# Counting repeated edges by shifted compares of one resident key table instead of a window of keys for each group

## The chip, the cores and the metric

The kernel runs on one core of a Trainium2 chip. The metric is the device time of one execution in microseconds (us). PE is the tensor engine, DVE the vector engine, ACT the scalar engine, POOL the GpSimd engine and SP the engine that only issues transfers. A name such as L951 is line 951 of the kernel before.

## The reference

Two layers of message passing over a graph with 3125 nodes and 103125 edges, the edges sorted by `dst`; every feature has 64 columns.

```python
h = relu(layernorm(x))
# layer 0, edges -> nodes
m = concat([edge_attr_64, h[src], h[dst]]);  m = relu(m @ We1 + be1);  m = relu(m @ We2 + be2)
agg = segment_sum(m @ We3 + be3, dst)
g = concat([h, agg]); g = relu(g @ Wn1 + bn1); g = relu(g @ Wn2 + bn2); x = x + g @ Wn3 + bn3
# layer 1, nodes <- nodes
h = relu(layernorm(x))
q = softmax(h[src] @ u - h[dst] @ u + c)          # 8 heads
y = sum over m of segment_sum(q[:, m] * h[dst] * edge_weight, src) @ w[m]
x = x + y + b
```

In layer 1 the sum goes over `src`, but the edges lie in the order of `dst`. The kernel uses that the graph is symmetric: for each edge it looks up the weights of the reverse edge by a key, `dst * 4096 + src`, in the list of keys of a node, and divides by how many edges share the key. At the end a proof is computed: the number of equal keys found in layer 1 must be `E + 2 * (number of pairs of edges with equal keys)`. That number of pairs is what the changed code counts, in layer 0. Where the proof fails, a slower path computes layer 1 again; with these inputs it doesn't.

## The kernel before

Each engine has its own program; semaphores join them. Edges go in 275 groups of 375 (`GE`), three blocks of 125 partitions (`TG` = 3, `P` = 125). Four groups (`RB`) are in flight: most tiles have four buffers, `j` is the buffer and `t` the turn. `over_groups` writes the first eight groups out, then loops over turns 2 to 67 with four groups each, then writes the last groups out. `back(step, t, j, k)` calls a step for the group `k` places behind.

The start (0 to 82 us): layer norm of `x`, indices turned to columns, tables `table_src` (SP, L407) and `table_dst_parts` (three bf16 parts of a table, made by DVE in L991 and L994 and written by SP in L432), and keys: DVE computes `key_raw` (L903), `key_own` (L905, the key of each edge in the layout of a group) and `key_back` (L907); ACT copies the keys beside the weights (L702, L704), converts them to integers (L703) and writes `keys_and_weights` and `keys` to HBM with four transfers on its own queue (L706 to L710). Before its first load SP waits for the table and for the keys (L435).

The first pass (layer 0, L415 to L435 and the `_w` functions), for group g:
- SP loads the edge features into `X` (L415), the `dst` values into `KBT` (L419), a window of keys into `HK` (L424: for each edge the 64 keys that follow its own), and 48 rows of the table into `BW` (L429). Each load waits until the buffer's last reader is through; `HK` waits for L971 of group g - 4.
- ACT copies three columns of `src` into `slot_s` (L713, for group g + 4), and POOL issues three indirect gathers from `table_src` into `X` (L563), which need them.
- DVE compares `KBT` with the window's nodes: `OT` (L951). PE fills time with `filler` products (L1311), transposes `X` (L1319), multiplies (L1328, L1329, then L1337, each behind an ACT copy, L718, L724, L729), and sums the group's edges into its window of 16 nodes (L1347) with `OE` (L956). DVE adds that to `sT` (L965).
- For the pairs DVE compares the group's `HK` with `key_own`, three instructions of 125x64 (L971), and sums their 192 columns into three columns of `pairs` (L977).

On DVE the order in a step for group g is: L951 of g, L971 of g - 2, L956 of g - 2, L977 of g - 2, L965 of g - 3.

Between the passes PE computes the nodes' layers and DVE the degree sums (L1019 to L1034, the sum over `pairs` among them, L1022), from which POOL gathers the lists of keys (L631) into `sm`. The second pass (layer 1, from L571) gathers rows of node values and lists into `G`.

`G` is used in the second pass only. Before, the buffers `KB`, `S`, `SL` and `C` of the slower path are cut out of it.

## Time and profile before

| | us |
|---|---|
| median of three runs | 2379.73 |
| lowest, highest | 2379.11, 2381.61 |
| the profiled execution | 2381.61 |
| its span in the trace | 2379.8 |
| PE, DVE, ACT, POOL busy | 1681.6, 1423.2, 556.3, 1625.9 |

The profile is of one execution. Busy times are from the trace; the span runs from the first instruction to the last, and the profiled execution's own time is 1.8 us longer. PE's busy time holds the filler products, which compute nothing (375.1 us, L1311). POOL's is nearly all gathers: 825 in the first pass (789.6 us) and 825 in the second (795.6 us).

### The profile page before, as it was taken

Reading aid. Unit: us, or ns where it says so; the run is one execution under the profiler, and the core shown is the slowest. Engines: PE = TensorE matmul, PEld = TensorE weight load, DVE = VectorE, ACT = ScalarE, POOL = GpSimd, SP = SyncE. Lnnn points to the kernel's source line nnn. Section 1 sums busy time; section 2 is a strip of 40 time slices with the busy share of each in tenths; the row PEclk is TensorE's granted clock in tenths of the full one; section 3 lists DMA queues with packets and bytes.
Section 4 is the critical chain, followed back from the end, with each engine's and each line's share of the span. In section 5 each row is a group of like instructions: output and inputs, shape, how many; then the busy total and the mean of one; then the engine's idle time right before and its main releaser. Section 6 shows DMA issues by size and latency. Waiting matters only on the chain.

```text
span 2379.8 us, 53485 instructions
## 1 busy us (share of the span) xinstructions
PE 1681.6 (71%) x9991; PEld 1176.9 (49%) x9991; DVE 1423.2 (60%) x6162; ACT 556.3 (23%) x1978; POOL 1625.9 (68%) x1700
## 2 busy tenths in 40 slices
PE   4698898988998898889845555555555555555654
PEld 3365555555555555556434444444444444444544
DVE  5344444444444444443358888888888888888885
ACT  2233333333333333332111111111111111111110
POOL 2677777777777777774446767676676766767673
PEclk7789999899989989998555555555555555555555
DMA  2544444444444444442243333333333333333332
GB/s 64 114 99 101 97 94 101 97 96 101 95 98 98 98 96 101 97 98 59 51 89 91 92 90 92 90 94 90 91 94 90 94 90 92 92 89 94 90 94 56
DMA packets 373832, 216.97 MB, mean 91 GB/s; under 512 B 303455, under 2 KB 347006, under 8 KB 373806
## 3 DMA queue, kind: packets, MB, share of 16 engines
q0 software_dynamic: 66800, 113.26, 21.3%
q1 hardware_dynamic: 305322, 102.18, 18.7%
q10 hardware_dynamic: 1684, 1.24, 0.2%
q8 instruction: 9, 0.15, 0.0%
q14 instruction: 17, 0.14, 0.0%
HBM read 209.80 MB, written 6.69 MB: 91 GB/s over the span
## 4 chain that ended last, share of the span: by engine, by line
DVE 30%; issue 25%; POOL 17%; PE 14%; DMA 6%; DVEq 6%; ACT 0%; POOLq 0%; SPq 0%; ACTq 0%
POOL X L563 17%; DVE EQW L1106 4%; DMA X<-table_src,slot_s 3%; DVE EQW L1112 3%; DVE OT L951 3%; PE bank L1328 3%; PE bank L1311 2%; DVE EX L1152 2%; DVEq L1171 2%; DVE r L1144 2%; DVE r L1148 2%; DVE r L1139 2%; PE bank L1337 2%; DVE OE L1157 2%; DVE sT L1173 2%
## 5 line engine op out<-in xcount | busy, mean ns | idle before, releaser
L571 POOL DMA_INDIRECT G<-table_node_and_list,slot_s x825 | 795.6, 964 | 379.7 <-issue 210.7
L563 POOL DMA_INDIRECT X<-table_src,slot_s x825 | 789.6, 957 | 301.3 <-issue 281.9
L1446 PE MATMUL bank<-Q,G 125*64 125x128 f32 x1650 | 415.1, 424 | 180.5 <-DVE Q L1165 180.4
L1446 PEld LDWEIGHTS bank<-Q,G 125*64 125x64 f32 x1650 | 313.8, 221 | 193.5 <-issue 125.0
L1311 PE MATMUL bank<-filler 128*128 128x384 bf16 x1100 | 375.1, 341 | 2.8 <-issue 2.8
L965 DVE TENSOR_TENSOR sT<-sT,bank 65x16 f32 x275 | 46.2, 168 | 548.3 <-PE bank L1347 518.2
L1457 PE MATMUL bank<-R,w_z 65*64 65x64 f32 x1104 | 133.8, 316 | 278.1 <-DVE sT L1173 278.1
L951 DVE TENSOR_SCALAR OT<-KBT,base_p 48x375 bf16<-48x375 int32 x550 | 233.4, 424 | 97.6 <-DMA KBT<-in_dst 42.4
L1457 PEld LDWEIGHTS bank<-R,w_z 65*64 65x64 f32 x1104 | 122.9, 224 | 282.3 <-issue 281.0
L1328 PE MATMUL bank<-XT,w_ex 128*64 128x375 f32 x550 | 250.6, 540 | 0.0
L1319 PE MATMUL bank<-ident,X 125*128 125x125 f32 x825 | 146.6, 289 | 135.0 <-DMA X<-table_src,slot_s 102.7
L1337 PEld LDWEIGHTS bank<-w,H 65*125 65x125 f32 x1650 | 230.9, 199 | 0.0
L1337 PE MATMUL bank<-w,H 65*125 65x64 f32 x1650 | 220.6, 272 | 0.0
L718 ACT COPY XT<-bank 128x375 f32<-128x375 f32 x275 | 129.9, 472 | 365.5 <-PE bank L1319 354.3
L786 ACT ACTIVATE EX<-L 125x24 f32<-125x24 f32 x275 | 61.1, 222 | 630.6 <-DVE L L1130 630.6
L713 ACT COPY slot_s<-src_i 125x3 int32 (+1 forms) x558 | 108.4, 195 | 383.0 <-PE bank L1446 367.3
L1319 PEld LDWEIGHTS bank<-ident,X 125*128 125x128 f32 x825 | 96.3, 146 | 179.0 <-issue 127.3
L1438 PEld LDWEIGHTS bank<-UW,OT 48*125 48x125 bf16 x825 | 106.0, 207 | 151.9 <-DVE OT L951 107.7
L724 ACT ACTIVATE H<-bank 64x375 f32<-64x375 f32 x275 | 131.3, 477 | 189.9 <-PE bank L1329 186.9
L1438 PE MATMUL bank<-UW,OT 48*125 48x8 bf16 x825 | 129.9, 249 | 53.0 <-DVE OT L951 29.9
L1165 DVE TENSOR_TENSOR Q<-OE,EX 125x384 f32<-125x384 f32 x275 | 155.0, 564 | 15.4
L1116 DVE TENSOR_REDUCE found<-EQW 125x384 f32 (+1 forms) x275 | 152.1, 553 | 14.2
(168 smaller groups left out, 2051.1 us busy)
## 6 DMA issues: line engine op xcount, KB each, us to landing
KBT<-in_dst SPq DMA_DIRECT2D x550, 70.3 KB, 2.1
X<-in_edge_attr SPq DMA_DIRECT2D x275, 93.8 KB
HK<-keys SPq DMA_DIRECT2D x275, 93.8 KB
X<-table_src,slot_s POOLq DMA_INDIRECT x825
G<-table_node_and_list,slot_s POOLq DMA_INDIRECT x825
BW<-table_dst_parts SPq DMA_DIRECT2D x275, 6.0 KB
UW<-table_logit_src_parts SPq DMA_DIRECT2D x275, 0.8 KB
table_node_and_list<-sm SPq DMA_DIRECT2D x1, 1562.5 KB
```

The lines of the kernel that those rows point to most:

```text
L563: pool.indirect_dma_start(X[:, j, q, D:2 * D], None, tA, bass.IndirectOffsetOnAxis(ap=slot_s[:, j, q:q + 1], axis=0)).then_inc(gat_a[0][j] ...
L571: pool.indirect_dma_start(G[:, j, q, :], None, tH, bass.IndirectOffsetOnAxis(ap=slot_s[:, j, q:q + 1], axis=0)).then_inc(g_gather[j], 16)
L951: dve.tensor_scalar(OT[:, j, :], KBT[:, j, :], base_p[:, bass.ds(RB * t + j, 1)], None, ALU.is_equal).then_inc((f_OT, u_OT)[l], 1)
L1116: dve.tensor_reduce(found[:, bass.ds((RB * t + j) * TG, TG), :], EQW[:], AX_X, ALU.add).then_inc(u_found, 1)
L1165: dve.tensor_tensor(Q[:, j % 2], OE[:, j].unsqueeze(2).to_broadcast([P, TG, M, WG]), EX[:, j].unsqueeze(3).to_broadcast([P, TG, M, WG]), A ...
L1311: pe.matmul(to[:, 0:384], filler[:, 0:128], filler[:], start=True, stop=True)
L1319: last = pe.transpose(bank[j % 2][:, q * P:(q + 1) * P], X[0:P, j, q, :], ident[0:P, 0:P])
L1328: pe.matmul(bank[2 + j % 2][0:D, 0:GE], w_ex[:], XT[:, j, :], start=True, stop=False)
L1337: last = pe.matmul(bank[4 + j % 2][0:P, q * D:(q + 1) * D], H1[:, j, q * P:(q + 1) * P], w2[:], start=True, stop=True)
L1438: last = pe.matmul(bank[4 + j % 2][0:P, q * M:(q + 1) * M], OT[:, j, q * P:(q + 1) * P], UW[:, j, :], start=True, stop=True)
L1446: last = pe.matmul(bank[2 + j % 2][0:D, 0:WM], G[0:P, j, q, 0:D], Q[:, j % 2, q].rearrange("p m n -> p (m n)"), start=(q == 0), stop=(q == ...
L1457: last = pe.matmul(bank[6][0:D, 0:RB * WG], w_z[:, m, :], R[:, m].rearrange("c j n -> c (j n)"), start=(m == 0), stop=(m == M - 1))
```

## The change

The number of pairs is counted in another way. Instead of 64 following keys for each edge of a group (`HK`), the keys lie in SBUF once, as `KS`: partition p holds the keys 825p to 825p + 890, that is its 825 edges and the 66 that follow. In turn t of the loop (2 to 67) one instruction compares the 825 keys with those t - 1 places further on, and one reduction sums the result into one column of `pairs`. That makes 66 shifts (`SHIFTS`); the 64-key window made 64.

- DVE: L971 and L977 go; in the loop, at j = 1, `same_keys` stands behind L951 and `count_same` behind L956. `key_own` (L905) goes. `pairs` has 67 columns. The first eight groups are written out by hand, so that a wait for `keys_in` can stand ahead of the loop.
- SP: the load of `HK` with its wait for DVE goes, and the wait for `keys_out` (L435).
- ACT: the copy to integers (L703) goes, keys are written as fp32; after the step of the fifth group two loads of `KS` are issued on ACT's queue.
- Memory: `KS` and the result `KQ` lie in `sm`. `KB`, `S`, `SL` and `C` get their own space.

```diff
-        tK = nc.dram_tensor("keys", (E + LL,), I32, kind="Internal").ap()
+        tK = nc.dram_tensor("keys", (E + EP,), F32, kind="Internal").ap()
...
+        KS = smf[0:P, 0:EP + SHIFTS]
+        KQ = smf[0:P, EP + SHIFTS:2 * EP + SHIFTS]
...
-                    done(sp, f_same, t, j, RB)
-                    sp.sem_inc(sp_go, 1)
-                    keys = tK[bass.ds(g * GE + 1, GE + LL - 1)]
-                    sp.dma_start(HK[:, j], bass.AP(keys.tensor, keys.offset, [[1, P], [P, TG], [1, LL]])
-                                 ).then_inc(hk_load[j], 16)
...
-                sp.wait_ge(keys_out, 64)
...
-                act.copy(key_int, key_raw)
...
+                if isinstance(t, int) and (t, j) == (1, 0):
+
+                    act.wait_ge(keys_out, 64)
+                    act.dma_start(KS[:, 0:EP], tK[0:E].rearrange("(p i) -> p i", p=P)).then_inc(keys_in, 16)
+                    act.dma_start(KS[:, EP:], tK[EP:EP + E].rearrange("(p i) -> p i", p=P)[:, 0:SHIFTS]
+                                  ).then_inc(keys_in, 16)
...
-            win(dve.scalar_tensor_tensor(out=key_own[:], in0=dst_f[:], scalar=KEY, in1=src_f[:], op0=ALU.mult,
-                                         op1=ALU.add))
...
+            def same_keys(t):
+
+                dve.tensor_tensor(KQ, KS[:, 0:EP], KS[:, bass.ds(t - 1, EP)], ALU.is_equal).then_inc(f_KQ, 1)
+
+            def count_same(t):
+                dve.wait_ge(f_KQ, t - 1)
+                dve.tensor_reduce(pairs[:, bass.ds(t - 1, 1)], KQ, AX_X, ALU.add)
...
-                back(same_next, t, j, 2)
+                if not isinstance(t, int) and j == 1:
+                    same_keys(t)
                 back(window_e, t, j, 2)
-                back(count_same, t, j, 2)
+                if not isinstance(t, int) and j == 1:
+                    count_same(t)
...
+                for s in range(2 * RB):
+                    body0w(s // RB, s % RB)
+                dve.wait_ge(keys_in, 32)
+                with dve.Fori(2, TURNS) as t:
```

On DVE, in the loop of the first pass, the group with j = 1 reads before:

```order
L951 TENSOR_SCALAR OT<-KBT,base_p 48x375
L971 ISA
L971 TENSOR_SCALAR same<-HK,key_own 125x64
L971 ISA
L971 TENSOR_SCALAR same<-HK,key_own 125x64
L971 ISA
L971 TENSOR_SCALAR same<-HK,key_own 125x64
L956 REGISTER_ALU
L956 TENSOR_TENSOR OE<-iota_g,rel_g 125x48
```

and the changed kernel, in its own line numbers (L943 is L951 of before, L948 is L956, L957 is L965):

```order
L943 TENSOR_SCALAR OT<-KBT,base_p 48x375
L961 REGISTER_ALU
L961 TENSOR_TENSOR sm<-sm 125x825
L948 ISA
L948 TENSOR_TENSOR OE<-iota_g,rel_g 125x48
L965 REGISTER_ALU
L965 TENSOR_REDUCE pairs<-sm 125x1
L955 ISA
L955 TENSOR_LOAD first_of
```

In the other three groups of a turn nothing stands between L943 and L948, nor between L948 and the register load L955. The load of `first_of` and the add L965 stood behind L977 before.

On ACT, at the fifth group's step, the changed kernel reads (L707 is L718 of before, L702 is L713, L713 is L724 and L718 is L729):

```order
L707 COPY XT<-bank 128x375
L702 COPY slot_s<-src_i 125x3
L713 ACTIVATE H<-bank 64x375
L718 ACTIVATE H<-bank 125x3x64
L728 DMA sm<-keys 125x825
L729 DMA sm<-keys 125x66
L707 COPY XT<-bank 128x375
L702 COPY slot_s<-src_i 125x3
```

Before, L718 of the sixth group followed L729 at once; now two loads stand ahead of it and of the slots of the tenth group.

## Rows read from the trace of the kernel before

**Rows 1.** Busy us of PE, PEld, DVE, ACT, POOL by stretch; PE clock, DMA share, GB/s

```profile
120.00:1080.00 960.00, 857.73 (x5595) 527.56 (x5594) 398.95 (x1784) 349.40 (x1017) 728.07 (x762) 0.95 0.47 98
1120.00:1200.00 80.00, 68.20 (x219) 42.01 (x217) 21.92 (x50) 13.36 (x28) 26.37 (x26) 0.52 0.21 48
1225.00:2340.00 1115.00, 636.94 (x3499) 523.04 (x3500) 911.37 (x4041) 148.38 (x809) 776.46 (x806) 0.51 0.37 92
```

**Rows 2.** The page's costliest groups (L563), then its durations and POOL's waits ahead of it

```profile
L563 POOL DMA_INDIRECT X<-table_src,slot_s x825 | 789.6, 957 | 301.3 <-issue 281.9
...
L563 POOL DMA_INDIRECT X<-table_src,slot_s x825: 940/945/1867, 61.0 to 1105.9; - x165
...
  ACT slot_s L713: 19.5, 47
```

**Rows 3.** Timeline of the start: start, duration, engine, line, operation, idle before

```profile
51.05 1.00 DVE L905 SCALAR_TENSOR_TENSOR key_own<-dst_f,src_f 125x825 f32<-125x825 f32 x1
...
57.03 1.77 ACTq L709 DMA_DIRECT2D keys_and_weights<-no_key  x1
...
60.93 1.02 DVE L991 CAST G<-ab 125x1600 bf16<-125x1600 f32 x1
60.99 1.87 POOL L563 DMA_INDIRECT X<-table_src,slot_s  x1 [45.04 <-issue]
61.98 0.32 SPq L432 DMA_DIRECT2D table_dst_parts<-G  x1
...
76.93 0.27 SPq L415 DMA_DIRECT2D X<-in_edge_attr  x1
...
82.04 0.94 POOL L563 DMA_INDIRECT X<-table_src,slot_s  x1 [5.45 <-ACT slot_s L713]
```

**Rows 4.** SP's own waits, 45 to 82 us, and when L435 was over

```profile
SPq L415 <- DMA table_dst_parts<-G: 13.0, 1, 13.0
...
L435 SPq EVENT_SEMAPHORE  x1: 17/17/17, 63.9 to 63.9; - x1
```

**Rows 5.** Timeline: first, longest and last of 65 long gathers, with L971

```profile
85.79 1.05 POOL L563 DMA_INDIRECT X<-table_src,slot_s  x1 [0.30 <-issue]
85.94 0.57 DVE L971 TENSOR_SCALAR same<-HK,key_own 125x64 bf16<-125x64 int32 x3
...
86.54 0.35 DVE L977 TENSOR_REDUCE pairs<-same 125x3 f32<-125x192 bf16 x1
...
891.34 1.29 POOL L563 DMA_INDIRECT X<-table_src,slot_s  x1 [0.30 <-issue]
...
1102.01 1.08 POOL L563 DMA_INDIRECT X<-table_src,slot_s  x1 [0.30 <-issue]
```

**Rows 6.** Timeline of the second pass: gathers beside L1165 and L951

```profile
1602.63 0.40 DVE L951 TENSOR_SCALAR OT<-KBT,base_p 48x375 bf16<-48x375 int32 x1
...
1602.77 1.08 POOL L571 DMA_INDIRECT G<-table_node_and_list,slot_s  x1 [0.30 <-issue]
...
1609.27 0.95 POOL L571 DMA_INDIRECT G<-table_node_and_list,slot_s  x1 [0.30 <-ACT slot_s L713]
1609.28 0.58 DVE L1165 TENSOR_TENSOR Q<-OE,EX 125x384 f32<-125x384 f32 x1
```

**Rows 7.** Timeline: slots of the tenth group, its gather, DVE's ninth group

```profile
95.69 0.20 ACT L713 COPY slot_s<-src_i 125x3 int32<-125x3 int32 x1
...
100.98 0.94 POOL L563 DMA_INDIRECT X<-table_src,slot_s  x1 [0.30 <-issue]
...
105.56 0.41 DVE L951 TENSOR_SCALAR OT<-KBT,base_p 48x375 bf16<-48x375 int32 x1 [0.26 <-issue]
```

**Rows 8.** Timeline: PE's last segment of the pass, and DVE's sums after it

```profile
1116.16 0.50 PE L1347 MATMUL bank<-OE,H 125*65 125x16 f32 x6 [0.26 <-DVE OE L956]
...
1132.83 1.01 DVE L1022 TENSOR_REDUCE proof<-pairs 125x1 f32<-125x825 f32 x1
1136.77 0.18 DVE L1024 COPY deg_up<-bank 125x25 f32<-125x25 f32 x1 [2.93 <-PE bank L1382]
```

More of the change, by code:

```diff
@@ L47 @@
 HW = HV + 2 * LL
+SHIFTS = TURNS - 2
+EP = E // P
 def chunk_blocks(c):
@@ L129, in build_gnn @@
         start_i = sb("start_i", [LANES, NB], I32)
-        key_own = sb("key_own", [P, NT])
-        HK = sb("HK", [P, RB, TG, LL], I32)
-        same = sb("same", [P, 2, TG, LL], BF16)
-        pairs = sb("pairs", [P, NT])
+        pairs = sb("pairs", [P, SHIFTS + 1])
         proof = sb("proof", [P, 4])
@@ L182, in build_gnn @@
         Y = sb("Y", [P, 2, TG, D])
+        KB = sb("KB", [P, 2, GE], I32)
+        S = sb("S", [P, 2, TG, P])
+        SL = sb("SL", [P, TG, P])
         dd = sb("dd", [P, 4, TG])
+        C = sb("C", [P, 2, TG, DC])
         slot_d = sb("slot_d", [P, 2, TG], I32)
         slot_c = sb("slot_c", [P, 2, TG], I32)
[L186 to L190 removed]
         U = sb("U", [P, 2, TG, M])
@@ L241, in build_gnn @@
         keys_ready, keys_split = sem("keys_ready"), sem("keys_split")
-        keys_out = sem("keys_out")
-        hk_load = [sem(f"hk_load{j}") for j in range(RB)]
+        keys_out, keys_in = sem("keys_out"), sem("keys_in")
         deg_pe, deg_dve, start_ready = sem("deg_pe"), sem("deg_dve"), sem("start_ready")
@@ L255, in build_gnn @@
         g_gather = [sem(f"g_gather{j}") for j in range(RB)]
-        f_T, f_XT, f_OT, f_h1, f_H1, f_h2, f_H2, f_OE, f_seg, f_acc, f_same = (
-            sem(f"f_{n}") for n in ("T", "XT", "OT", "h1", "H1", "h2", "H2", "OE", "seg", "acc", "same"))
+        f_T, f_XT, f_OT, f_h1, f_H1, f_h2, f_H2, f_OE, f_seg, f_acc, f_KQ = (
+            sem(f"f_{n}") for n in ("T", "XT", "OT", "h1", "H1", "h2", "H2", "OE", "seg", "acc", "KQ"))
         u_OT, u_U, u_log, u_max, u_L, u_EX, u_EQ, u_EW, u_found, u_sum, u_den, u_rec, u_scale, u_head, u_OH = (
@@ L965, in add_window @@
                 dve.tensor_tensor(to, to, bank[6 + j % 2][0:DC, 0:WG], ALU.add).then_inc(f_acc, 1)
-            def same_next(t, j):
-                dve.wait_ge(hk_load[j], (t + 1) * 16)
-                for q in range(TG):
-                    last = dve.tensor_scalar(same[:, j % 2, q, :], HK[:, j, q, :],
-                                             key_own[:, bass.ds((RB * t + j) * TG + q, 1)], None, ALU.is_equal)
-                last.then_inc(f_same, 1)
-            def count_same(t, j):
-                done(dve, f_same, t, j)
-                dve.tensor_reduce(pairs[:, bass.ds((RB * t + j) * TG, TG)], same[:, j % 2], AX_X, ALU.add)
+            def same_keys(t):
[3 more added lines that the diff above has]
+                dve.tensor_reduce(pairs[:, bass.ds(t - 1, 1)], KQ, AX_X, ALU.add)
             def body0w(t, j):
                 back(lambda t, j: window_t(0, t, j), t, j, 0)
-                back(same_next, t, j, 2)
+                if not isinstance(t, int) and j == 1:
+                    same_keys(t)
                 back(window_e, t, j, 2)
-                back(count_same, t, j, 2)
+                if not isinstance(t, int) and j == 1:
+                    count_same(t)
                 back(add_window, t, j, 3)
@@ L994, in _ @@
                         win(dve.tensor_tensor(of_b, of_b, b_parts[:, :, k, :], ALU.subtract))
-                over_groups(dve, body0w)
+                for s in range(2 * RB):
+                    body0w(s // RB, s % RB)
+                dve.wait_ge(keys_in, 32)
+                with dve.Fori(2, TURNS) as t:
+                    for j in range(RB):
+                        body0w(t, j)
+                for s in range(TURNS * RB, NG + DEPTH):
+                    body0w(s // RB, s % RB)
                 dve.wait_ge(f_acc, NG)
```

16 lines of the change are left out of this document (4 added, 12 removed).

## The prediction

> **What bounds the kernel now.** I read first the busy time by stretch [rows 1]. The first pass over the edges is the stretch 120 to 1080 us: 762 gathers of GpSimd keep POOL busy for 728.1 of 960 us, DVE is busy for 399 us, and DMA for 0.47 of its time. Between the passes (1120 to 1200) PE is the busiest, at a granted clock of 0.52. In the second pass (1225 to 2340) DVE is, for 911 of 1115 us. The change touches only the first pass, its start and what follows it, so the question is what sets the pace there.
>
> The gathers' own row answers it [rows 2]: 825 of them, 0.940 us at least, 0.945 us in the median and 0.957 us in the mean, and POOL's idle time ahead of them is nearly all "issue", 0.30 us before each. One gather costs 0.945 + 0.305 = 1.25 us and a group of three 3.75 us. 275 groups would take 1031 us; the first starts at 61.0 and the last, from 1105.9, ends 0.94 us later, which makes 1046 us. The surplus of 15 us is 5.4 us of one wait at the start (the gather at 82.04 waits for the slots of ACT [rows 3]) and gathers that took longer than 0.945 us: 789.6 - 825 x 0.945 = 10.0 us. PE, DVE and ACT have time left in this pass: ring buffers of four groups stand between them and POOL, and the 19.5 us that POOL waited for ACT hold that one wait of 5.45 us; the other 46 are the same 0.30 us as an issue gap.
>
> So work that is taken off DVE or DMA gains nothing by being less. It gains where it made a gather longer, and where it stood in the startup or at the end of the pass.
>
> **Collisions of DVE and POOL.** The first gather took 1.87 instead of 0.94 us while DVE's cast L991 ran [rows 3]; POOL was to wait at 76.6 us anyway, so those 0.92 us cost nothing. Of the other 824 gathers, 68 took over 1.00 us. In 65 of them a compare of L971 (the key compare which the change removes) runs within 0.35 us after the gather's start, in 25 of these L951 too; the first (85.79), the last (1102.01) and the longest (891.34: 1.29 us) stand in [rows 5]. The excess of all 824 is 10.0 - 0.9 = 9.1 us, some 6 us with L971 alone there, 2.7 us with L971 and L951, and almost nothing without either. The Trainium skill (SBUF, section "Who interferes with whom") says the same: `tensor_scalar` can run in a mode that takes both SBUF ports, one of which GpSimd needs. The trace agrees, with 0.10 to 0.35 us for a gather met in that way.
>
> L951 stays. What it does alone is seen in the second pass: a gather that starts 0.14 us after it takes 1.08 us [rows 6]. If the two meet at random, L951 starts in that narrow place (some 0.15 to 0.2 us wide, of a gather's 1.25 us) in 12 to 16% of 275 groups, at 0.10 us: 3.3 to 4.4 us; 2.7 us is what it shares in now. So of 9.1 us about 2.7 to 4.4 us stay, and 4.7 to 6.4 us go. I take 5.5 us.
>
> **What is added in the loop.** In each of 66 turns of four groups DVE gets one compare of 125x825 with two operands in SBUF and one reduction of 125x825. Before shows both shapes: 1.00 us (L905, two operands [rows 3]) and 1.01 us (L1022, a reduction [rows 8]). That is 2.0 us a turn against 4 x (0.57 + 0.35) = 3.7 us removed (three L971 and one L977 for each group [rows 5]). In the group that has both, DVE spends 1.00 + 1.01 us beside some 0.8 us of L951 (0.41 us, [rows 7]), L956 and L965, 2.8 us in all and then about 1 us of register loads, in a period of 3.75 us; the sum's add L965 comes up to 1 us late once a turn, and PE needs it two groups later. Cost on the path: 0. If that cover were gone, it would be at most 66 x 1 us. Each group also loses its key load of 93.8 KB, and SP no longer waits for L971. Both make transfers earlier which POOL doesn't wait for: 0, not less, since no gather of the pass waits for a landing.
>
> Does the long compare hold up gathers? [Rows 6] have L1165, a multiply with two SBUF operands, 0.56 us long, that begins with a gather (1609.28, 1609.27): the gather took 0.95 us, and of the 68 gathers that begin within 0.12 us of such a multiply none took more. So 0. The Trainium skill's rule that speaks against this (same page and section) is that a DVE instruction with two SBUF inputs contends with a GpSimd instruction that reads SBUF, as an indirect gather's list of offsets lies there. By the trace this costs nothing measurable; it is a rival below.
>
> **The start.** DVE computes `key_own` (L905, 1.00 us) between the flag and the split of the table [rows 3]. Without it L991 and L994 are 1.0 us earlier, and with them SP's write of the split table (61.98), its landing, SP's first loads (76.93), the first transpose and the slots for which the gather at 82.04 waits. All of this is one chain, so 1.0 us is gained. SP's wait for the keys (L435), also dropped, is worth nothing: it was over at 63.9 us, while SP then stood 13.0 us more behind the table's write [rows 4]. ACT's integer copy L703 (1.33 us) goes too; it only lets the keys' transfers start earlier, against the end of another one; between nothing and 0.5 us of delay for the first gather, which has 5.4 us of room.
>
> **Two loads on ACT's queue.** They are issued once, after the fifth group's step, at about 95 us. The longest issue of ACT's queue before was 1.77 us (L709 [rows 3]); two take at most 3.5 us. Behind them on ACT stand the copy of the next group and its slots; these were done at 95.89 and POOL used them at 100.98 [rows 7], 5 us of room. DVE waits for the two before its loop, whose first instruction ran at 105.56, and the 412 KB of keys land in some 3 to 5 us: the 1209 KB that ACT's queue wrote ahead of L709, from 56 us on, were through by 63.9 [rows 3, 4], at 150 KB a us. That is by 103.5 us at the latest. Cost 0, bounds 0 to 2 us.
>
> **The end of the pass and after.** PE's last segment waited 0.26 us for OE, which stands behind L971 [rows 8]; without the key work DVE gets there earlier: 0.3 us (0 to 0.6). The sum over `pairs` shrinks from 825 to 67 columns (L1022, 1.01 us), but DVE then waits 2.93 us for PE: 0. PE works there at the lower of its two clocks; the granted clock of 0.52 there [rows 1] is nearly all the lower one (1.2 GHz). What PE does in 4 us at the higher one takes it 4 us more at the lower at most; with a fall of the clock that much sooner or later I allow 2 us either way, and nothing in the sum. Elsewhere nothing moves.
>
> **Sum**, against the profiled execution (2381.6 us with a span of 2379.8): 1.0 + 5.5 + 0.3 = 6.8 us. That execution is the slowest of three; against their median of 2379.7 the forecast is 2372.9 us. What a measurement can tell from no change is about 0.2%, 4.8 us.
>
> **Rivals.**
> A. L951 takes over the collisions. DVE reaches L951 straight after the add, and gathers that L971 lengthened may meet L951, or other instructions, instead. Against it: the 0.15 us place is narrow. For it: PE, and with it L951, follows the landing of gathers, so the phase is not really random, and where key transfers no longer jitter the landings, it may be less so. With 5.7 us or more of the 9.1 us left, the gain is 1.3 + 0 to 3.4 us: 2375.0 to 2378.4.
> B. The same in full: L951 locks onto the place 0.14 us before a gather, in nearly each group. Price: 0.13 us x 275 = 36 us, less 1.3 and the 9.1 us of today's excess: 2405 us. Every second group would give 2387. The change is a loss from 80 such groups on (10.4 us at 0.13 us).
> C. The new compare holds gathers. It covers 1.0 us of 1.25, and would meet one gather a turn, for half its length on average: 66 x 0.5 = 33 us, so 2406 us; it cancels the gain from 0.10 us a turn. [Rows 6] speak against it. This is where the skill's rule on two SBUF inputs would lead.
> D. The change gains more: no collisions left (9.1 us) and a later fall of the clock (2 us): 2367 to 2369.
>
> **Chances.** Forecast, 2370 to 2375: 0.56. A: 0.26. B: 0.06, C: 0.04. D: 0.08. Most of A lies within 0.2%; faster by over 0.2% (below 2375.0) is 0.60, within it 0.31, slower 0.09. The range of 80% goes from 2368.5 (most of D left out) to 2379.
>
> **What would show each step.** Right, if gathers keep a median of 0.945 us and their mean falls from 0.957 us to between 0.948 and 0.951; the fifth group's gather starts at 81.0; those still over 1.00 us lie beside L951's compare, and none beside the 125x825 compare; POOL again never waits for slots after the start; the second pass keeps its length within 1 us. Wrong, if the gap between gathers differs from 0.305 us, if the mean stays at 0.957 (A) or passes 0.96 (B), if two or more gathers of each turn are long near the compare (C), or if ACT's loads make POOL or DVE wait near 100 us.

## The result, and the profile after

The changed kernel takes 2416.8 us (median of four runs, 2416.3 to 2418.8), the kernel before 2379.6 in the same runs. The ratio is 1.0154, with a 95% interval from 1.0142 to 1.0167: it is slower by 37 us. The forecast was 2372.9 us, in a range from 2368.5 to 2379. It missed, in its sign too. What came is the mechanism of its rival C, which had got a chance of 0.04.

In the changed kernel the gathers of the first pass stand on L553, those of the second on L561; the long compare is L961, its reduction L965, the window compare (L951 before) is L943.

The busy time by stretch comes first, in the columns and the stretches of [rows 1]:

```profile
120.00:1080.00 960.00, 853.53 (x5330) 521.99 (x5330) 294.53 (x848) 332.88 (x969) 738.12 (x729) 0.91 0.32 69
1120.00:1200.00 80.00, 75.12 (x341) 44.82 (x340) 14.76 (x59) 17.92 (x47) 33.44 (x35) 0.69 0.14 33
1225.00:2340.00 1115.00, 624.73 (x3438) 513.25 (x3437) 891.57 (x3939) 148.00 (x794) 770.67 (x790) 0.51 0.37 92
```

DVE did 104 us less in the first stretch and DMA fell from 0.47 to 0.32, as the change intends. But POOL got through 729 gathers where it had made 762, and was busy for 738.1 us against 728.1. The gathers' own rows say why (the page's costliest groups, then durations with the first and the last start), against [rows 2]:

```profile
L553 POOL DMA_INDIRECT X<-table_src,slot_s x825 | 834.3, 1011 | 300.6 <-issue 264.9
...
L553 POOL DMA_INDIRECT X<-table_src,slot_s x825: 940/944/2172, 61.4 to 1149.8; - x165
L561 POOL DMA_INDIRECT G<-table_node_and_list,slot_s x825: 940/946/1316, 1254.6 to 2387.4; - x165
```

The median gather is unchanged (944 against 945 ns), and so is POOL's idle time ahead of them (300.6 against 301.3 us). The sum of their durations rose by 44.7 us, from 789.6 to 834.3. So a few gathers became very long. One turn in the middle of the pass, as a timeline of DVE and POOL, shows which:

```profile
609.94 0.94 POOL L553 DMA_INDIRECT X<-table_src,slot_s  x1 [0.30 <-issue]
610.24 0.17 DVE L957 TENSOR_TENSOR sT<-sT,bank 65x16 f32 x1 [2.67 <-PE bank L1344]
610.48 0.58 DVE L943 TENSOR_SCALAR OT<-KBT,base_p 48x375 bf16<-48x375 int32 x1
610.99 0.99 DVE L961 TENSOR_TENSOR sm<-sm 125x825 f32<-125x825 f32 x1
611.19 1.73 POOL L553 DMA_INDIRECT X<-table_src,slot_s  x1 [0.30 <-issue]
611.91 0.19 DVE L948 TENSOR_TENSOR OE<-iota_g,rel_g 125x48 f32<-125x48 f32 x1
612.10 1.01 DVE L965 TENSOR_REDUCE pairs<-sm 125x825 f32 x1
613.23 0.94 POOL L553 DMA_INDIRECT X<-table_src,slot_s  x1 [0.30 <-issue]
```

The compare runs from 610.99 to 611.98. The gather that begins 0.20 us behind its start takes 1.73 us, 0.79 more than usual, and 611.19 + 0.79 is 611.98: it does nothing until the compare is over. The reduction, as long, begins at 612.10 beside the last part of that gather and adds nothing. Each of the 66 compares of the pass met one gather, at 0.19 to 1.23 us; together 52 us, 0.79 us in the mean.

Where the 37.8 us between the two profiled executions (spans of 2379.8 and 2417.6 us) come from, by the starts of gathers:

| stretch | before | after | difference |
|---|---|---|---|
| span's start to the fifth group's first gather | 82.0 | 80.6 | -1.4 |
| from there to the last gather of the first pass | 1023.9 | 1069.2 | +45.3 |
| to the first gather of the second pass | 101.6 | 104.8 | +3.2 |
| to its last gather | 1141.2 | 1132.8 | -8.4 |
| to the end | 31.1 | 30.2 | -0.9 |

Three things had thus to be explained: the 45 us, whose cause the timeline suggests; the 8.4 us that the untouched second pass gained, which the forecast had at nothing; and the start.

### The profile page after: what moved, and what is told of

It reads as the page before. It is cut to its first block, busy times and chain, and to the rows that moved or that the text cites. A ratio compares the mean times of both kernels' runs of the same rounds, so it can differ in the third digit from the quotient of the medians.

```text
span 2417.6 us, 50381 instructions
## 1 busy us (share of the span) xinstructions
PE 1718.0 (71%) x9991; PEld 1194.3 (49%) x9991; DVE 1317.0 (54%) x5192; ACT 555.0 (23%) x1977; POOL 1680.1 (69%) x1700
## 4 chain that ended last, share of the span: by engine, by line
DVE 30%; issue 24%; PE 17%; DMA 11%; POOL 10%; DVEq 6%; ACT 1%; SPq 0%; ACTq 0%; POOLq 0%
POOL X L553 10%; DMA X<-table_src,slot_s 8%; DVE EQW L1103 4%; DVE EQW L1109 3%; PE bank L1325 3%; DVE OT L943 3%; PE bank L1308 3%; PE bank L1316 3%; PE bank L1334 2%; DVE EX L1149 2%; DVE r L1141 2%; DVE OE L1154 2%; DVE r L1136 2%; DVE r L1145 2%; DVEq L1168 2%
## 5 line engine op out<-in xcount | busy, mean ns | idle before, releaser
L561 POOL DMA_INDIRECT G<-table_node_and_list,slot_s x825 | 805.1, 976 | 362.2 <-issue 209.7
L553 POOL DMA_INDIRECT X<-table_src,slot_s x825 | 834.3, 1011 | 300.6 <-issue 264.9
L957 DVE TENSOR_TENSOR sT<-sT,bank 65x16 f32 x275 | 46.2, 168 | 710.7 <-PE bank L1344 675.6
L1308 PE MATMUL bank<-filler 128*128 128x384 bf16 x1100 | 385.3, 350 | 2.2 <-issue 2.2
L943 DVE TENSOR_SCALAR OT<-KBT,base_p 48x375 bf16<-48x375 int32 x550 | 234.2, 426 | 92.7 <-DMA KBT<-in_dst 43.3
L1325 PE MATMUL bank<-XT,w_ex 128*64 128x375 f32 x550 | 263.9, 566 | 0.0
L1316 PE MATMUL bank<-ident,X 125*128 125x125 f32 x825 | 151.8, 297 | 144.2 <-DMA X<-table_src,slot_s 114.4
L1334 PEld LDWEIGHTS bank<-w,H 65*125 65x125 f32 x1650 | 239.4, 205 | 0.0
L1334 PE MATMUL bank<-w,H 65*125 65x64 f32 x1650 | 228.3, 278 | 0.0
L707 ACT COPY XT<-bank 128x375 f32<-128x375 f32 x275 | 129.9, 473 | 387.4 <-PE bank L1316 355.2
L702 ACT COPY slot_s<-src_i 125x3 int32 (+1 forms) x558 | 108.4, 195 | 381.5 <-PE bank L1443 366.6
L713 ACT ACTIVATE H<-bank 64x375 f32<-64x375 f32 x275 | 131.3, 477 | 209.4 <-PE bank L1326 209.4
L1308 PEld LDWEIGHTS bank<-filler 128*128 128x128 bf16 x1100 | 136.8, 124 | 55.9 <-issue 55.9
```

What stands on the lines that cost most here:

```text
L553: pool.indirect_dma_start(X[:, j, q, D:2 * D], None, tA, bass.IndirectOffsetOnAxis(ap=slot_s[:, j, q:q + 1], axis=0)).then_inc(gat_a[0][j] ...
L561: pool.indirect_dma_start(G[:, j, q, :], None, tH, bass.IndirectOffsetOnAxis(ap=slot_s[:, j, q:q + 1], axis=0)).then_inc(g_gather[j], 16)
L713: act.activation(H1[0:D, j, :], bank[2 + j % 2][0:D, 0:GE], ACT.Relu).then_inc(f_H1, 1)
L943: dve.tensor_scalar(OT[:, j, :], KBT[:, j, :], base_p[:, bass.ds(RB * t + j, 1)], None, ALU.is_equal).then_inc((f_OT, u_OT)[l], 1)
L1308: pe.matmul(to[:, 0:384], filler[:, 0:128], filler[:], start=True, stop=True)
L1316: last = pe.transpose(bank[j % 2][:, q * P:(q + 1) * P], X[0:P, j, q, :], ident[0:P, 0:P])
```

## The experiments

Four theories were to be told apart for the first pass. One: an operation of VectorE with two operands in SBUF holds a gather that is due while it runs. Two: any long operation does. Three: it is the repeated, shifted reading of one tile. Four: what counts is where in the turn the compare stands.

**The compare left out.** Its place is taken by an increment of its semaphore, and the reduction sums the keys themselves; it leaves the finding of equal keys out. (Here, in the run with one key and in the one without any counting, the proof's test on the number of pairs is replaced by one that always holds.)

```diff
-                dve.tensor_tensor(KQ, KS[:, 0:EP], KS[:, bass.ds(t - 1, EP)], ALU.is_equal).then_inc(f_KQ, 1)
+                dve.sem_inc(f_KQ, 1)
...
-                dve.tensor_reduce(pairs[:, bass.ds(t - 1, 1)], KQ, AX_X, ALU.add)
+                dve.tensor_reduce(pairs[:, bass.ds(t - 1, 1)], KS[:, 0:EP], AX_X, ALU.add)
```

> The changed kernel without its 125x825 compare; the reduction of 825 columns stays but sums the keys themselves, so the count of pairs is left out, and the proof's count is taken as fulfilled so that the same path runs. Theory (the compare holds the gathers): in the trace of the changed kernel the 66 gathers met by a compare are 52.3 us longer than 0.945 us in sum, the other gathers of the pass only some 2 us; so this run is 52 us shorter than the changed kernel's 2416.8, about 2364.5, and the gathers' mean is 0.948 us. Rival 1 (the compare of KBT, L951 of before, locks onto the gathers, and would do so without the new compare): 2400 or more. Rival 2 (the lengthening is by something else that the turn does at j = 1, as the reduction): 2410 to 2417.

Measured: 2365.8 us (ratio 0.9946, 0.9929 to 0.9962). The gathers' group of that page:

```profile
L553 POOL DMA_INDIRECT X<-table_src,slot_s x825 | 780.9, 947 | 301.8 <-issue 257.9
```

The sum of the gathers is 53.4 us less than with the compare, and the time from the fifth group to the last gather 53.3 us less (1015.9 us against 1069.2). The reduction of 825 columns is still there, 66 times, and costs nothing. This run also gives the zero of the scale: 1015.9 us, with only two gathers 0.1 us or more over their usual length. Against it the kernel before has 7.9 us of stretched gathers (1023.9).

**One operand is a single key, repeated.** The first operand keeps its 825 keys, the second reads one number of each partition 825 times; the finding of equal keys is left out with it.

```diff
-                dve.tensor_tensor(KQ, KS[:, 0:EP], KS[:, bass.ds(t - 1, EP)], ALU.is_equal).then_inc(f_KQ, 1)
+                dve.tensor_tensor(KQ, KS[:, 0:EP], KS[:, bass.ds(t - 1, 1)].to_broadcast([P, EP]), ALU.is_equal).then_inc(f_KQ, 1)
```

> The compare keeps its length of 825 columns, but its second operand is one key repeated along the row (step 0) instead of the shifted row; the count of pairs is left out by that, and the proof's count is taken as fulfilled. The second pass's multiply of 0.56 us had a repeated operand and never held a gather. Theory A (an instruction with two SBUF operands holds a gather whatever its operands' steps): 2417, as the changed kernel. Theory B (a repeated operand is not read through the port which the gather needs): about 2365, as without the compare.

Measured: 2415.9 us (1.0164, 1.0147 to 1.0181). In this turn of its timeline the gather is held from its start to the compare's end (1054.73), 0.49 us:

```profile
1053.73 1.00 DVE L961 TENSOR_TENSOR sm<-sm 125x825 f32<-125x825 f32 x1
1054.23 1.43 POOL L553 DMA_INDIRECT X<-table_src,slot_s  x1 [0.30 <-issue]
```

Theory three falls: how much of SBUF the operand covers has no weight.

**The compare in three parts.** Three compares of 275 columns, one behind each of three groups' window compares, and one reduction a turn.

```diff
-                dve.tensor_tensor(KQ, KS[:, 0:EP], KS[:, bass.ds(t - 1, EP)], ALU.is_equal).then_inc(f_KQ, 1)
+                lo, n = (j - 1) * (EP // 3), EP // 3
+                dve.tensor_tensor(KQ[:, lo:lo + n], KS[:, lo:lo + n], KS[:, bass.ds(t - 1 + lo, n)],
+                                  ALU.is_equal).then_inc(f_KQ, 1)
...
-                if not isinstance(t, int) and j == 1:
-                    same_keys(t)
+                if not isinstance(t, int) and j >= 1:
+                    same_keys(t, j)
...
-                if not isinstance(t, int) and j == 1:
+                if not isinstance(t, int) and j == 3:
                     count_same(t)
```

> The changed kernel with its compare cut into three of 275 columns, one in each of the groups j = 1, 2, 3, and the reduction at j = 3. The trace of the changed kernel shows that a gather that starts while the compare runs, or up to 0.25 us before it, ends 0.945 us after the compare's end. By that, pieces of 0.35 us that start at random cost 3 x (0.6/1.25) x 0.3 = 0.43 us a turn, 28 us in all against 52: about 2393. Rival (each meeting costs a fixed time whatever the compare's length, 0.79 us): three pieces cost more than one, 2440 or more.

Measured: 2385.0 us (1.0028, 1.0014 to 1.0043), 8 us below the forecast of about 2393. 83 gathers were held, 0.21 us in the mean and 17.6 us in all. A turn:

```profile
206.87 0.65 DVE L943 TENSOR_SCALAR OT<-KBT,base_p 48x375 bf16<-48x375 int32 x1
207.44 0.42 DVE L961 TENSOR_TENSOR sm<-sm 125x275 f32<-125x275 f32 x1
207.65 1.16 POOL L553 DMA_INDIRECT X<-table_src,slot_s  x1 [0.30 <-ACT slot_s L702]
```

Again the excess, 0.21 us, is what is left of the compare (207.86 - 207.65). The 198 short compares take 84 us in all, more than the 66 us of the 66 long ones, and the price is a third: a short compare meets fewer gathers and holds each for less.

**The fixed operand in PSUM.** This isolates the operand's place. Half of the keys at a time stand in bank 7, each half in a loop of 33 turns, with two compares a turn; the segments of a group have bank 6 alone.

```diff
-                dve.tensor_tensor(KQ, KS[:, 0:EP], KS[:, bass.ds(t - 1, EP)], ALU.is_equal).then_inc(f_KQ, 1)
+                lo, n = part_[0] * HALF, (HALF, EP - HALF)[part_[0]]
+                first_turn = (2, 2 + SHIFTS // 2)[part_[0]]
+                for i in range(2):
+                    ins = dve.tensor_tensor(KQ[:, i * n:(i + 1) * n], bank[7][0:P, 0:n],
+                                            KS[:, bass.ds(2 * (t - first_turn) + 1 + i + lo, n)], ALU.is_equal)
+                ins.then_inc(f_KQ, 1)
...
-                fill(bank[6 + j % 2])
+                fill(bank[6])
```

> The changed kernel with one thing different: the fixed operand of the comparison stands in the TensorE accumulator (PSUM bank 7) and not in SBUF, so each comparison reads SBUF once. A bank holds 512 numbers, so the keys go in two parts of 413 and 412 columns, each in a loop of its own of 33 turns with two comparisons a turn (as many results as before) and one reduction over both; the segment sums then have one bank and not two. Theory (a VectorE operation holds back a gather that starts beside it only where both its operands stand in SBUF): no gather is held by a comparison, the excess of the 825 gathers over 0.949 us is 1 to 3 us and not 54, and the time is that of the kernel without the comparison, 2364 to 2369 us. Rival (any long comparison holds gathers, wherever the operand stands): 66 or more gathers held 0.3 to 0.8 us each, 2385 to 2416 us. A third way, that TensorE stands for the one bank: 1 or 2 us for each of 66 turns where it waits, 2400 us or more, with no excess in the gathers.

Measured: 2368.8 us (0.9947, 0.9933 to 0.9960 against the kernel before), as the theory had it. The page's group of gathers, and a turn of the timeline with both compares in one row:

```profile
L554 POOL DMA_INDIRECT X<-table_src,slot_s x825 | 783.6, 950 | 302.3 <-issue 261.0
...
362.23 1.06 DVE L966 TENSOR_TENSOR sm<-bank,sm 125x413 f32<-125x413 f32 x2
362.43 0.94 POOL L554 DMA_INDIRECT X<-table_src,slot_s  x1 [0.30 <-issue]
```

Place, length and distance (0.20 us) are those of the turn at 610.99 shown above, and the gather takes 0.94 us instead of 1.73. 66 gathers begin while one of these compares runs, and none takes more than 0.03 us over its usual length. Theory two falls, and one holds. The third way (PE waiting for its one bank) didn't show.

**A copy in the compare's place.** One operand, in SBUF; the finding of equal keys is left out.

```diff
-                dve.tensor_tensor(KQ, KS[:, 0:EP], KS[:, bass.ds(t - 1, EP)], ALU.is_equal).then_inc(f_KQ, 1)
+                dve.tensor_copy(KQ, KS[:, bass.ds(t - 1, EP)]).then_inc(f_KQ, 1)
```

> The changed kernel with a plain copy of the 825 shifted keys in place of the comparison (one operand, in SBUF, same place, same writes); it leaves the finding of equal keys out. Theory one (only an operation with two operands in SBUF holds gathers): no gather held, 2364 to 2368 us. Theory two (a fast copy or cast from SBUF to SBUF holds too, as the first gather of the pass did, 1.87 us beside a 1.02 us cast): the copy takes about 0.5 us and holds 66 gathers 0.2 to 0.4 us each, 13 to 26 us, so 2378 to 2392 us.

Measured: 8262 us, which says nothing on the question. Its proof still tested the number of pairs, so the program went on into its general branch, which I had not thought of. Its first pass has run by then and can be read:

```profile
L553 POOL DMA_INDIRECT X<-table_src,slot_s x825 | 806.9, 978 | 302.4 <-issue 265.3
...
1078.06 0.56 DVE L961 COPY sm<-sm 125x825 f32 x1
1078.27 1.30 POOL L553 DMA_INDIRECT X<-table_src,slot_s  x1 [0.30 <-issue]
```

The gathers' sum is 26 us above that of the run without the compare, and the one shown is held for 0.36 us, up to the copy's end at 1078.62. So a fast copy within SBUF (825 columns in 0.56 us, where the compare took 1.00) holds gathers with one operand, just as the cast L991 held the first gather in [rows 3]. Theory one has to be widened by such copies and casts.

The copy does one thing more. Another turn:

```profile
152.19 1.47 POOL L553 DMA_INDIRECT X<-table_src,slot_s  x1 [0.30 <-issue]
...
152.96 0.57 DVE L961 COPY sm<-sm 125x825 f32 x1
```

This gather began 0.77 us *ahead* of the copy and still ends 0.52 us late. 14 gathers that began 0.69 to 0.78 us ahead of a copy lost 0.44 to 0.53 us each, 7 of the 26 us. Beside the compare of the changed kernel the eight gathers that began 0.72 to 0.78 us ahead lost 0.04 us at most. Why the two differ stays open.

The Trainium skill (SBUF — State Buffer, section "Who interferes with whom") names both kinds as ones that contend with GpSimd, two inputs in SBUF and the two-port modes of `copy` and `cast`, and exempts `tensor_reduce`. The traces agree in all three, with 0.79 us for a compare, 0.36 us for a copy and nothing for 66 reductions.

**The same compare at another place of the turn.** It is issued behind the addition to the sums (L957) and not behind the window compare.

```diff
                 back(lambda t, j: window_t(0, t, j), t, j, 0)
-                if not isinstance(t, int) and j == 1:
-                    same_keys(t)
                 back(window_e, t, j, 2)
-                if not isinstance(t, int) and j == 1:
+                if not isinstance(t, int) and j == 2:
                     count_same(t)
                 back(add_window, t, j, 3)
+                if not isinstance(t, int) and j == 1:
+                    same_keys(t)
```

> The changed kernel with the comparison issued at another place of the turn: behind the addition to the sums of a group, and not behind the window comparison; its reduction one group later. In the run without the comparison that addition begins 0.24 us after a gather began, in 230 of 260 cases within 0.1, so the comparison would begin some 0.49 us after a gather began, end at 1.48, and meet the next gather, due at 1.25. Theory (a gather that began first is not held; one that is due while the comparison runs is held to its end; the traces had 0.2 to 0.3 us of hold where the gather came 0.7 to 0.8 us after the comparison's start): 66 holds of some 0.22 us, 15 us, so 2378 to 2388 us, with the same operands and the same length as the changed kernel. Rival (the length of the comparison alone sets the cost, wherever it stands): 2410 to 2418 us.

Measured: 2364.6 us (0.9931, 0.9915 to 0.9948). The operands are unchanged, the length nearly (1.02 us), and nearly all of the cost is gone; the gathers' sum is 783.1 us. A turn, DVE and POOL:

```profile
1028.37 0.94 POOL L553 DMA_INDIRECT X<-table_src,slot_s  x1 [0.30 <-issue]
1028.60 0.17 DVE L957 TENSOR_TENSOR sT<-sT,bank 65x16 f32 x1 [2.74 <-PE bank L1344]
1028.70 1.02 DVE L961 TENSOR_TENSOR sm<-sm 125x825 f32<-125x825 f32 x1
1029.62 0.94 POOL L553 DMA_INDIRECT X<-table_src,slot_s  x1 [0.30 <-issue]
```

The gather that began first (1028.37) goes on undisturbed beside the compare, as all 66 that began 0.24 to 0.67 us ahead of one did. The next one begins at 1029.62, 0.92 us behind the compare's start, and isn't lengthened. Both theories were off in the size: 15 us were expected of the better one, and 2 us came. The compare began 0.10 us behind the start of the addition, where I had taken 0.25, and the hold was over some 0.13 us ahead of the compare's end: gathers 0.89 to 0.98 us behind its start went free, and those at 0.78 to 0.86 lost 0.03 to 0.11 us. In the changed kernel L948 follows the compare at once, and the hold lasts to the compare's end; that L948 makes the difference wasn't tried. The addition keeps this place because PE, for which it waits, itself follows the gathers' landings.

**The kernel before without its counting of pairs.** The load of the next keys, the compares L971 and the reduction L977 are left out.

```diff
-                    done(sp, f_same, t, j, RB)
-                    sp.sem_inc(sp_go, 1)
-                    keys = tK[bass.ds(g * GE + 1, GE + LL - 1)]
-                    sp.dma_start(HK[:, j], bass.AP(keys.tensor, keys.offset, [[1, P], [P, TG], [1, LL]])
-                                 ).then_inc(hk_load[j], 16)
...
-                back(same_next, t, j, 2)
                 back(window_e, t, j, 2)
-                back(count_same, t, j, 2)
```

> The kernel before without the load of the next keys, the four small comparisons of each group and their reduction; it leaves the counting of pairs out. By the reading that the small comparisons stretched some 40 gathers (9.1 us of excess in all, of which up to 2 were put down to other operations): the excess falls to 1 or 2 us and the time to 2371 to 2373 us. Rival 1 (the excess goes to the neighbouring operations, as they too read SBUF twice): no shorter than 2377. Rival 2 (the second pass gains its 9 us here too, since what is removed on VectorE in the first pass moves the code of the second): 2362 to 2365 us.

Measured: 2363.3 us (0.9924, 0.9909 to 0.9939): a larger gain than the collision theory or rival 1 had forecast, and inside rival 2. From the fifth group to the last gather it took 1015.8 us, 8.1 us less than before (of 9 us of excess 1 is left), and the second pass gained another 7.8 us, from 1141.2 to 1133.4 between its first and last gather, though not one instruction of it differs.

**The tiles of the slow path cut from G again.** The change gives KB, S, SL and C tiles of their own, which moves the tiles behind them; here they are cut from G as before.

```diff
-        KB = sb("KB", [P, 2, GE], I32)
...
+        Gf = G[0:P].rearrange("p j q f -> p (j q f)")
+        KB = Gf[:, 0:2 * GE].bitcast(I32).rearrange("p (j e) -> p j e", j=2)
```

> The changed kernel with KB, S, SL and C again cut out of G, as before; nothing else differs. The second pass, from its first gather to the end, took 1163.0 us in the changed kernel and 1172.3 before, though no instruction of it differs. Theory (where the tiles lie in SBUF decides): 2426, the second pass again 1172. Rival (it is the phase in which the second pass begins, or code elsewhere): within 3 us of 2417, or any value between.

Measured: 2416.0 us (1.0161, 1.0145 to 1.0178), with the second pass as short as after the change (1132.3 us between its gathers). Where the tiles lie isn't the reason.

**Idle settings ahead of the second pass.** VectorE gets 7 or 29 settings of one number, once, before its loop.

```diff
+            for i in range(7):
+                dve.memset(pad[:, i:i + 1], 0.0)
             dve.wait_ge(yT_zero, 1)
             over_groups(dve, body1w, DEPTH1)
```

> The kernel before with 7 tiny settings of a number (one partition, one number) ahead of VectorE's loop of the second pass. Nothing in the loop is changed. Theory (where VectorE's loop of the second pass stands in its code sets a pause of 0.11 us in each of its 66 turns): a turn of the second pass of 16.46 us in place of 16.60 if the new place is a better one, so 2371 us; if the place has no weight, 16.60 us a turn and 2379 to 2380 us.

> As the run with 7 settings, with 29 of them: the same loop at a third place in VectorE's code. By the theory of the code's place a turn of 16.46 or 16.60 us, and 2371 or 2380 us, not necessarily what 7 settings give; by its rival (the place has no weight) 16.60 us a turn and 2379 to 2380 us in both.

Measured: 2380.9 us with 7 (0.9997, 0.9987 to 1.0006) and 2373.5 us with 29 (0.9968, 0.9956 to 0.9980). A run of 29 instructions that do nothing useful makes the kernel before 8 us faster. (The tile `pad` is the same in both runs. The settings end over 3 us ahead of the second pass's first gather, so they don't delay it.) Then the same on the version with the operand in PSUM, whose second pass was already the short one:

> The version with the operand in PSUM, with 15 tiny settings of a number ahead of VectorE's loop of the second pass. So far a turn of that pass took 16.60 us in two kernels and 16.46 to 16.50 in seven, and a pause of 0.11 us moved from the fourth group of a turn to the third when 29 settings were added. Theory (the place of the code decides): the pauses move among the groups again, and the turn takes 16.38 to 16.60 us, so 2362 to 2378 us. Rival (the second pass of this version has its value, whatever stands ahead): 16.46 us a turn and 2368 to 2369 us.

> As the run with 15 settings, with 45 of them: by the theory of the code's place another pattern of pauses over the four groups, 16.38 to 16.60 us a turn, 2362 to 2378 us; by the rival 16.46 us a turn and 2368 to 2369 us.

Measured: 2377.4 us with 15 (0.9985, 0.9976 to 0.9995) and 2371.4 us with 45 (0.9958, 0.9941 to 0.9975), against 2368.8 without any (each ratio is to runs of the kernel before beside it). 15 settings took the gain of the second pass back in full. The mean distances of VectorE's multiply (L1165 before) from group to group within a turn of four, and the median turn, from the traces:

| kernel | 1 to 2 | 2 to 3 | 3 to 4 | 4 to 1 | median turn, us |
|---|---|---|---|---|---|
| before | 3.89 | 4.66 | 3.97 | 4.06 | 16.60 |
| before, 7 settings | 3.89 | 4.67 | 3.98 | 4.07 | 16.60 |
| PSUM, 15 settings | 3.89 | 4.67 | 3.98 | 4.07 | 16.60 |
| before, 29 settings | 3.88 | 4.67 | 4.03 | 3.93 | 16.50 |
| PSUM, 45 settings | 3.88 | 4.67 | 4.03 | 3.93 | 16.50 |
| PSUM, no settings | 3.88 | 4.67 | 3.98 | 3.94 | 16.46 |
| compare left out | 3.88 | 4.79 | 3.90 | 3.93 | 16.48 |
| after the change | 3.88 | 4.68 | 3.98 | 3.93 | 16.46 |

The kernel before and the version with the operand in PSUM, whose first passes differ, have the same slow pattern, the latter only with 15 settings; and with 29 and 45 they share a middle one. How the pass begins doesn't explain it: from its first gather to VectorE's first multiply it takes 15.2 us before and 14.8 with 7 settings, both slow, and 15.2 us in the version with the operand in PSUM, which is fast. Nor does scatter: its ten executions with 15 settings (2376.0 to 2379.3 us) all lie above the five without (2366.8 to 2369.1). The pause is seen in the idle time ahead of the addition of a group's sums, in brackets. First the version with the operand in PSUM, one turn:

```profile
1601.31 0.16 DVE L1184 TENSOR_TENSOR sT<-sT,bank 64x16 f32 x1 [0.59 <-issue]
1605.48 0.16 DVE L1184 TENSOR_TENSOR sT<-sT,bank 64x16 f32 x1 [0.23 <-issue]
1609.46 0.16 DVE L1184 TENSOR_TENSOR sT<-sT,bank 64x16 f32 x1 [0.25 <-issue]
1613.34 0.16 DVE L1184 TENSOR_TENSOR sT<-sT,bank 64x16 f32 x1 [0.22 <-issue]
```

Then the same with 15 settings ahead of the loop:

```profile
1601.89 0.16 DVE L1185 TENSOR_TENSOR sT<-sT,bank 64x16 f32 x1 [0.59 <-issue]
1606.05 0.16 DVE L1185 TENSOR_TENSOR sT<-sT,bank 64x16 f32 x1 [0.23 <-issue]
1610.12 0.16 DVE L1185 TENSOR_TENSOR sT<-sT,bank 64x16 f32 x1 [0.35 <-issue]
1614.02 0.16 DVE L1185 TENSOR_TENSOR sT<-sT,bank 64x16 f32 x1 [0.22 <-issue]
```

The third has 0.35 us of idle time in place of 0.25; in the trace the register that this addition needs is loaded that much later. A turn becomes 0.14 us longer (16.60 less 16.46), and 66 turns about 9 us. That the place of the loop in VectorE's code decides where the pause falls is shown by these four runs, which differ from the version without settings in nothing else but the tile `pad`; why a place is a good or a bad one stays open.

## Why the prediction was wrong

**What bounds the pass: right.** The gap between gathers stayed at 0.30 us, their median at 0.94, and the pass became longer by what the gathers did: 45.3 us, against 44.7 us more in their durations.

**"Does the long compare hold up gathers? 0": this is the step that failed.** It measured 0.79 us a turn, 52 us in all. I had the rule on two SBUF inputs before me and set it aside for 68 gathers beside L1165, none of which took longer [rows 6]. But those 68 began before the multiply or with it. They were a sample of one phase, not of the question. The trace of before had the answer in the gathers that began *behind* the start of such an operation. These rows of its second pass, DVE and POOL, stand in none of the groups that the prediction reads:

```profile
1233.43 0.36 DVE L1112 TENSOR_TENSOR EQW<-EQW,G 125x192 f32<-125x192 f32 x1
1233.48 1.13 POOL L571 DMA_INDIRECT G<-table_node_and_list,slot_s  x1 [0.30 <-issue]
...
1247.44 0.56 DVE L1165 TENSOR_TENSOR Q<-OE,EX 125x384 f32<-125x384 f32 x1
1247.72 1.10 POOL L571 DMA_INDIRECT G<-table_node_and_list,slot_s  x1 [0.31 <-issue]
```

0.05 us behind the start of the 0.36 us operation a gather takes 1.13 us, 0.28 us behind the start of the 0.56 us one it takes 1.10. In all, 57 gathers of that pass begin 0.05 to 0.15 us behind L1112 and lose 0.08 to 0.19 us, most of them 0.09; 79 that begin over 0.2 us behind it lose nothing, so here too the hold is over some 0.13 us ahead of the operation's end. Of the four gathers that begin well behind the start of L1165 three lose 0.10 to 0.15 us. The prediction had only the gathers behind L951 as held in that pass (65, at 0.14 us each). The Trainium skill has the deciding half of the rule too, in the same place (SBUF — State Buffer, section "Who interferes with whom"): "Issue order, not op shape, decides who blocks". By it the 68 gathers could prove nothing. For the compares the trace agrees, with at most 0.01 us for the 66 gathers that began first in the run with the compare behind the addition, and up to 1.23 us for those that didn't. For the copy it differs: 0.44 to 0.53 us for 14 gathers that began first.

**Rival C: the right mechanism, with a term too small.** It had 66 x 0.5 = 33 us, half of the compare for a gather met at random. They don't meet at random, for two reasons. L943 stands directly ahead and holds gathers as well, so that one which falls due up to 0.23 us before the compare waits through both (2.17 us in the longest; 13 of the 66 did); with 1.25 us from gather to gather, 1.3 us of VectorE's work meet one each turn. And the gather ahead holds L943 in its turn. In the turn at 610.99 L943 begins 0.54 us behind a gather's start (609.94) and takes 0.58 in place of 0.41 us. It ends 1.12 us behind that start, as it does in all 30 turns in which it begins 0.46 to 0.62 us behind. The compare then stands at 1.05 us, and the next gather, due at 1.25, comes 0.20 us behind it. 30 of the 66 stood so, at 0.79 us each. 0.79 us was the mean too, not 0.5.

**Collisions of L971 (-5.5 us): right in kind, too small.** Nearly all of the old excess went, since the changed kernel without its compare takes 1015.9 us from the fifth group on and the kernel without any counting 1015.8. Of what I had kept for L951 alone, 2.7 to 4.4 us, less than 1 us was there. Rivals A and B, in which L951 takes the collisions over, fell: with the compare left out 2 of the 813 gathers after the start exceed their usual length by 0.1 us or more.

**The reduction, the loads on ACT's queue: right, 0.** The loads took 0.26 and 0.37 us on ACT's queue where I had allowed 3.5, and POOL waited for no slots there:

```profile
93.09 0.26 ACTq L728 DMA_DIRECT2D sm<-keys  x1
93.19 0.94 POOL L553 DMA_INDIRECT X<-table_src,slot_s  x1 [0.30 <-issue]
93.38 0.37 ACTq L729 DMA_DIRECT2D sm<-keys  x1
94.44 0.94 POOL L553 DMA_INDIRECT X<-table_src,slot_s  x1 [0.30 <-issue]
```

**The start (-1.0 us): wrong.** The tables were ready earlier, as forecast, but their landing took longer. Here it is after the change, against [rows 3]:

```profile
47.77 1.57 DVE L897 SCALAR_TENSOR_TENSOR hv<-sm 75x1375 f32<-75x1375 f32 x1
...
57.77 1.02 DVE L981 CAST G<-ab 125x1600 bf16<-125x1600 f32 x1
58.83 0.32 SPq L423 DMA_DIRECT2D table_dst_parts<-G  x1
...
75.45 0.26 SPq L411 DMA_DIRECT2D X<-in_edge_attr  x1
...
80.59 0.94 POOL L553 DMA_INDIRECT X<-table_src,slot_s  x1 [4.39 <-ACT slot_s L702]
```

Before, the key computation began here:

```profile
49.55 1.57 DVE L903 SCALAR_TENSOR_TENSOR hv<-sm 75x1375 f32<-75x1375 f32 x1
```

From it to the table's write it took 12.4 us before (49.55 to 61.98) and 11.1 now, a gain of 1.4. But from the write to SP's first load it takes 16.6 us and took 15.0 (61.98 to 76.93), so 1.7 us are lost again. Both numbers repeat in other runs (11.1 and 16.7 with the compare left out; 15.0 in the kernel without the counting, which keeps the old start), so the net of the start is +0.3 us instead of -1.0. The key computation began 1.8 us earlier in that execution, and so the fifth group's gather stands at 80.6 and not at 82.0: in the ten traces with the new start it lies between 80.6 and 82.9 us, 82.0 in the mean, and 81.9 in the four with the old one.

The packets in the traces show where the 1.7 us went. Before, the first packet of the table's write left at 62.8 us, just as the last one of the keys' writes on ACT's queue did (62.8). After the change it left at 60.1 us, 1.2 us behind its issue and not 0.8, while the keys' packets went on to 61.4; and the write took 14.8 us from there to its last packet, not 13.6. In the four traces with the old start the two overlap by 0.2 us at most, in the ten with the new one by 1.2 to 1.5 us. So the write had most likely to share with the keys, which the prediction counted only against the first gather (0 to 0.5 us). No run tries it.

**The second pass (0): wrong, -8.4 us.** I had argued that nothing of it moves, and nothing does but its place in VectorE's code. The runs with idle settings show that this alone changes the pass by 3 to 9 us: from 1141.2 to 1136.0 with 29 of them, and with the operand in PSUM from 1133.2 to 1141.7 with 15 and 1136.1 with 45.

**End of the pass (-0.3 us): not settled.** Between the passes this execution has 3.2 us more, but the run with the tiles cut from G again, whose first pass is the same, has 100.1 us there, and the 14 traces lie between 99.6 and 104.8, against 101.6 before; 0.3 us can't be seen in that scatter.

The sum as it should have been: 0.3 for the start, -8 for the old collisions, +52 for the new, about -8.5 for the second pass, which is 36, against 37 measured.

Two versions beat both kernels. Moving the compare behind the addition makes 2364.6 us with a few lines moved, and the operand in PSUM 2368.8 us. Each leaves 2 to 3 us of stretched gathers. Of the 16 us that the first gains on the kernel before, some 9 us are the place of the second loop, a gain that another edit may take away again.

## What to carry to other kernels

Where GpSimd's gathers are the bound, place each VectorE operation that reads two SBUF operands so that it starts just after a gather does; or give it an operand in PSUM, or cut it short. Its cost is about its end less the start of the gather that falls due meanwhile, and its own length matters only through that. For a fast copy within SBUF no run shows that the place helps: late in a gather it held even one that had begun. Before rows of a trace are taken as evidence against a hold, sort them by which of the two began first: for such two-operand operations only those where the gather came second can speak.

A difference under 0.5% may come from where a loop stands in an engine's code: here it was 0.14 us a turn. A few idle instructions ahead of it, in several numbers, tell such a gain from a real one.

## What the runs showed of the hardware

- A gather held by a VectorE operation ends later by about that operation's end less its own start: 0.79 us at 0.20 behind a compare of 0.99, 0.21 where 0.21 us of a short compare were left, 0.36 where 0.35 us of a copy were left. It isn't slowed but stopped. Where the operation stood alone the hold was some 0.13 us shorter: 0.11 us at 0.78 behind a compare of 1.02, 0.09 at 0.14 behind L1112 of 0.36, nothing at 0.23 behind the latter.
- A gather that runs already isn't held by a compare that starts 0.24 us behind it or later (at most 0.01 us for 66 of 66 in the run with it behind the addition), but it is by a copy that starts 0.69 to 0.78 us behind it (14 gathers, 0.44 to 0.53 us).
- It is so with a second operand that is one number read 825 times, and not with one in PSUM, at the same length.
- The other way round a running gather holds VectorE: the window compare L943, 0.41 us alone, takes up to 0.66 us where it begins 0.46 to 0.66 us behind a gather's start, and ends 1.12 us behind it; where it begins 0.31 to 0.44 or 0.70 to 0.79 us behind, it takes 0.41.
- VectorE's loop of the second pass took 16.46, 16.50 or 16.60 us a turn with the same instructions, by the number of idle instructions ahead of it alone.
